# Fourteen weight loads of a six-stage kernel wait for a named place of a slot

### Which function is being tuned?

```python
x = x + L0_xattn(ln(x), ctx)   # x0: cross attention, 16 heads of 32
x = x + L0_attn(ln(x))         # a0: u = solve_triangular(I + L, v); o = softmax(q k) u
x = x + L0_ffn(ln(x))          # f0: down(silu(gate(x)) * up(x)), weights rounded to fp8
x = x + L1_xattn(ln(x), ctx)   # x1: as x0, other weights
x = x + L1_attn(ln(x))         # a1: causal attention with a bias by distance
x = x + L1_ffn(ln(x))          # f1: x @ (sign(w) * mean|w|).T + bias
```

### Which lines change?

Two tables name fourteen units. Before its load is issued, each of the nine in `BEHIND_SCORES` also waits for the scores of the named slot to be done, and each of the five in `BEHIND_SOLVE` for the first half of the last solve step of the named slot. The wait for the buffer stays as it was.

```diff
+BEHIND_SCORES = {"a0k": 1, "a0v": 2, "a0o": 3, "gate0": 4, "gate1": 5, "a1k": 25, "a1v": 26, "a1o": 27, "sign": 28}
+BEHIND_SOLVE = {"gate2": 9, "up0": 10, "up1": 12, "down0": 13, "up2": 14}
...
                 if j >= 2:
                     sp.wait_ge(w_ready, j - 1)
+                if name in BEHIND_SCORES:
+                    sp.wait_ge(score_mm, attn_index(BEHIND_SCORES[name]) + 1)
+                if name in BEHIND_SOLVE:
+                    sp.wait_ge(solve_mm, 2 * SOLVE_STEPS * (a0_index(BEHIND_SOLVE[name]) + 1) - 1)
                 dst = raw[:, j % 2, :]
```

### Where does the old version spend its time?

One profiled execution on the slowest core, in us unless ns is written; L12 is line 12 of the kernel. 1 busy time (PEld: TensorE's weight loads), 2 busy tenths in 40 slices (PEclk: granted clock), 3 DMA queues, 4 the chain that ended last, 5 costly groups with the idle time before them and its releaser, 6 DMA issues.

```text
span 750.9 us, 34010 instructions
## 1 busy us (share of the span) xinstructions
PE 700.1 (93%) x15588; PEld 581.7 (77%) x15588; DVE 551.1 (73%) x1039; ACT 278.4 (37%) x504; POOL 104.6 (14%) x193
## 2 busy tenths in 40 slices
PE   8899998979999999997999999999999999999965
PEld 6687887768777777775889998987877888877854
DVE  6798857867888877876495363559998787777764
ACT  4533334433534434344483342535434121221121
POOL 3211121120110210200001010101103011111121
PEclk9899999999999999999899999999999999999986
DMA  8333100010101001010130030102320000000001
GB/s 293 117 118 82 44 7 3 7 59 4 60 4 59 5 3 60 9 56 4 58 119 24 1 127 1 57 5 71 113 67 3 4 3 2 3 17 17 17 30 42
DMA packets 16654, 33.32 MB, mean 44 GB/s; under 512 B 2048, under 2 KB 2176, under 8 KB 16512
## 3 DMA queue, kind: packets, MB, share of 16 engines
q1 hardware_dynamic: 15856, 29.95, 11.8%
q0 software_dynamic: 512, 1.05, 0.7%
q10 hardware_dynamic: 144, 0.15, 0.1%
HBM read 29.05 MB, written 2.10 MB: 41 GB/s over the span
## 4 chain that ended last, share of the span: by engine, by line
PE 79%; DVE 9%; issue 6%; ACT 2%; POOL 1%; DMA 1%; SPq 0%; ACTq 0%; DVEq 0%; POOLq 0%
PE ps L1162 14%; PE ps L1166 12%; PE ps L1164 12%; PE ps L1521 11%; PE ps L1304 8%; PE ps L1392 7%; PE ps L1535 6%; PE ps L1196 3%; PE ps L1325 2%; PE ps L1294 2%; PE ps L1366 2%; PE ps L1335 1%; DVE stats L792 1%; DMA xres<-x 1%; DVE row_max L813 1%
## 5 line engine op out<-in xcount | busy, mean ns | idle before, releaser
L1162 PE MATMUL ps<-wt,a_hi 128*128 128x512 f32 x252 | 105.8, 420 | 0.8 <-issue 0.7
L1166 PE MATMUL ps<-wt,a_lo 128*128 128x512 f32 x252 | 101.1, 401 | 0.0
L1164 PE MATMUL ps<-wt,a_hi 128*128 128x512 f32 x252 | 100.3, 398 | 0.5 <-issue 0.5
L459 POOL TENSOR_SCALAR norm<-mean_var 128x1 f32<-128x1 f32 x48 | 11.9, 247 | 563.7 <-DVE mean_var L793 563.1
L1392 PEld LDWEIGHTS ps<-solve 32*32 32x32 f32 (+2 forms) x5120 | 65.8, 105 | 30.2 <-issue 21.8
L1392 PE MATMUL ps<-solve 32*32 32x64 f32 (+3 forms) x5120 | 74.0, 208 | 14.8 <-issue 9.1
L1521 PE MATMUL ps<-a_hi,wt 128*128 128x256 f32 x320 | 79.8, 290 | 1.5 <-issue 1.2
L1521 PE MATMUL ps<-a_lo,wt 128*128 128x256 f32 x320 | 79.1, 284 | 0.0
L550 ACT ACTIVATE ex<-sc 128x512 f32<-128x512 f32 x32 | 20.2, 631 | 147.0 <-DVE sc L814 147.0
L1521 PEld LDWEIGHTS ps<-a_hi,wt 128*128 128x128 f32 x320 | 61.5, 192 | 2.0 <-issue 1.3
L1521 PEld LDWEIGHTS ps<-a_lo,wt 128*128 128x128 f32 x320 | 61.8, 193 | 0.2
(11 more groups left out here) (136 smaller groups left out, 1459.8 us busy)
## 6 DMA issues: line engine op xcount, KB each, us to landing
raw<-gate_w SPq DMA_DIRECT2D x3, 1024.0 KB, 5.3
raw<-up_w SPq DMA_DIRECT2D x3, 1024.0 KB, 5.7
raw<-down_w SPq DMA_DIRECT2D x3, 1024.0 KB, 5.4
raw<-a_wqkv SPq DMA_DIRECT2D x3, 1024.0 KB, 5.3
raw<-x_wo SPq DMA_DIRECT2D x2, 1024.0 KB, 6.1
raw<-a_wo SPq DMA_DIRECT2D x2, 1024.0 KB, 5.2
out<-xres SPq DMA_DIRECT2D x8, 256.0 KB, 2.0
xres<-x SPq DMA_DIRECT2D x1, 1280.0 KB, 9.9
```

Source lines behind the costliest of these rows:

```text
L1162: nc.tensor.matmul(dst, hi(k), w_hi_of(k), start=(k == 0), stop=False)
L1164: nc.tensor.matmul(dst, hi(k), w_lo_of(k), start=False, stop=False)
L1166: last = nc.tensor.matmul(dst, lo(k), w_hi_of(k), start=False, stop=(k == nk - 1))
```

### How fast was the old version?

| | before |
|---|---|
| time, median of 3 (lowest, highest) | 749.96 us (749.69, 754.6) |
| the profiled execution: time, span | 752.65 us, 750.9 us |
| TensorE busy, matmuls | 700.1 us, 93% |
| VectorE, ScalarE busy | 551.1 us, 278.4 us |
| units of f0, issue of the load to landing (medians by matrix) | 5.3 to 5.7 us |
| last start of a gate load (gate2) | 158.4 us |
| mean granted TensorE clock | 0.974 |

### What did the forecast say?

The prediction took TensorE to set the time, its matmuls busy 93% of the span. Gaps of 1.70 + 3.20 + 2.4 + 1.42 + 1.29, about 10 us, taken as 8, gave 742 us, range 736.5 to 749.5.

### Faster or slower?

New time over old: 0.9855, so faster.

| | before | after |
|---|---|---|
| time, median (lowest, highest) | 750.47 us (749.69, 754.6), 4 runs | 739.66 us (737.72, 744.97), 4 runs |
| ratio to before, 95% interval | | 0.9855 [0.9815, 0.9894] |
| the profiled execution: time, span | 752.65 us, 750.9 us | 738.55 us, 736.7 us |
| TensorE busy, matmuls | 700.1 us | 692.5 us |
| mean granted TensorE clock | 0.974 | 0.986 |

The kernel is 10.8 us faster. A second timing of the same two kernels gave 741.89 us (7 runs) against 750.22 us (17 runs), ratio 0.9889 [0.9847, 0.9931], so 8.3 us.

A forecast was written before the change was run, and what follows sets the result against it.

The forecast's parts named there:

- The 3.20 us gap in slot 9 and another 2.4 us of slow products behind it: Solve step at 162.33, after gate2's load starts at 158.4: 3.20 us gap plus some 2.4 us of slower products would go.
- The 1.70 us gap behind gate0 goes: gate0's load starts at 59.80; the 1.70 us issue gap opening at 65.49 was claimed to go.
- The 1.42 us behind down0 and the 1.29 us behind up2 go: Issue gaps at 288.34 and 318.19, after loads at 282.84 and 317.51, read as instruction fetches queued behind them; both would go.
- the gap at 344.73: A 1.28 us gap with no load near it, which the prediction said would stay.
- The 1.0 and 1.4 us of the second cross attention may go: Two gaps in the chain of the second cross attention that may go too, making 12.4 us in all.
- Nothing new waits for data, some gap may reappear: Moved loads still land in 5.3 to 5.7 us, well ahead of use; some gap may reappear elsewhere, so 8 us was taken.
- The 8 us taken: The gain the prediction settled on, below its sum of about 10 us, as some gap may reappear elsewhere.
- the sum of 10 us: Claimed savings behind gate0, gate2, down0 and up2: 1.70 + 3.20 + 2.4 + 1.42 + 1.29, about 10 us.

### Why was the prediction right?

**The cause.** TensorE's instructions come by DMA in blocks, 123 in the run, 2.02 MB. The load of gate2, 1 MB, used to start 2.95 us before the fourth of the five solve steps of slot 9, and the block that this step needed arrived only as the load drained; TensorE stood still for 3.20 us after 76 of the step's 128 products. In all eight profiles (six kernels, two of them profiled twice) the 77th product follows the end of that block's packet by 1.34 to 1.47 us, whatever the gap. With the load moved behind the first half of the slot's last solve step, the same place shows 0.33 us, and the slot takes 29.20 us instead of 35.56 (in the other profiles 30.02 and 30.34 us with gate2 late, 35.26 and 35.48 us with gate2 put back). Put back alone, with the other thirteen waits kept, gate2 brought the gap back (3.07 and 2.66 us in two profiles) and the kernel to 748.24 us, against 741.89 us for the whole change and 750.22 us before. Moved alone, it gained 4.2 us (745.46 against 749.65). So this one load is worth 4 to 6 us of the 8 to 11 us that the change gained in two timings. A first timing with gate2 put back doesn't fit; see what stays open.

**Which part of a load hurts.** A 1 MB copy within HBM at the old place, with gate2 itself late, brought back a gap of 2.38 us at the same product. So it is the traffic, not writes to SBUF and not a wait for the weights; the copy was profiled once. The gap is also longer where the load starts shortly before the step: 1.80 us when 4.35 us ahead, 2.66 to 3.20 us when 2.81 to 3.21 us ahead. A load that starts earlier has drained further when the block is due: with 4.35 us the block's packet started 0.42 us behind the step's first product, with 2.81 to 3.21 us 1.24 to 1.72 us behind it.

**A block can be late with no load.** The gaps of 1.45, 1.14 and 1.29 us that the changed kernel has in the solve steps of slots 8, 13 and 14 end 1.31 to 1.35 us behind the end of a block's packet too, and no load runs beside them. In slot 9 the next block's packet starts 1.04 to 1.56 us behind the 77th product in all eight profiles, takes some 1 us, and is used some 1.4 us behind its end. By these three (an estimate) a block can be used at the earliest some 3.5 us behind the one before it, and 128 tiny products take 1.7 to 2.0 us: where they use a block up sooner, TensorE waits, and a load only makes the wait longer.

**What the Trainium skill says of it.** "Runtime: NRT & Kernel Launch", section "Instruction fetch mechanics", says that instruction memory is refilled in 16 KiB blocks and that a crossing costs little, since it is mostly hidden. The trace agrees on the block (2.02 MB in 123 packets is 16.4 KB each); the second half held at this crossing where no load was under way, 0.20 to 0.34 us against up to 3.20 us, and not everywhere without one: the gap of 1.45 us in slot 8 stands at a crossing with no load beside it.

**Step by step.**
- The 3.20 us gap in slot 9 and another 2.4 us of slow products behind it: right. Slot 9 lost 6.36 us, 5.6 were claimed: 2.87 us at the gap, 3.09 us behind it, 0.40 us ahead of it. Behind the gap the granted clock was 0.50 for 6.00 us, the 1.2 GHz level; after the gap of 1.80 us, in the kernel with the nine waits of cross attention alone, the same products ran at full speed. The length of one gap doesn't settle it: in slot 8 after, behind a gap of 1.45 us, the clock was 0.58 from 126.6 to 129.5 us.
- The 1.70 us gap behind gate0 goes: right. It is gone, and the stretch from the scores of tile 2 to the a0 stage is 1.60 us shorter in the profile. In the eight profiles the gap stands in the two with gate0 early (1.70 and 1.44 us) and in none of the six with it late, where the next block's gap is 0.46 to 0.83 us instead of 0.16 and 0.17.
- The 1.42 us behind down0 and the 1.29 us behind up2 go: wrong, 2.7 us of the sum, of which 0.3 us came. After the change gaps of 1.14 us (at 279.18) and 1.29 us (at 309.29) stand in the same steps of slots 13 and 14, while down0 now starts at 284.36 and up2 at 315.36, behind them. Over the eight profiles the gap in slot 13 is 1.42 to 1.97 us with down0 early and 1.14 to 1.42 us with it late, that in slot 14 1.02 to 1.56 us with up2 early and 1.01 to 1.57 us with it late. These gaps had followed a load and were not, or hardly, caused by it: they are waits for a block that comes late by itself. Before, the block's packet in slot 14 started at 316.91, ahead of up2's issue at 317.51. The step that failed was to count every gap that a load preceded; the gap at 344.73, with no load near, had warned of it.
- The 1.0 and 1.4 us of the second cross attention may go: half right. The gap of 1.01 us behind a1k went (the stage is 1.2 us shorter there), that of 1.40 us behind sign is still 1.07 us, and 0.23 to 1.12 us in the six profiles with sign late.
- Nothing new waits for data, some gap may reappear: right. No wait of TensorE for a weight appeared. The gap of slot 8 grew from 0.62 to 1.45 us, but not by the change as far as the profiles show: the other six have 1.17 to 1.72 us there, among them the kernel before with gate2 alone moved, which does the same as before up to slot 9.
- The 8 us taken were about what the two timings show (10.8 and 8.3 us), but not for all the reasons given: of the sum of 10 us, 2.4 us did not come, and 4.9 us of the profiled difference lie where no moved load acts (below), so that the number came out may be luck in part.

**What stays open.** 4.9 of the 14.2 us between the two profiled spans lie where no moved load acts: 1.4 us ahead of the scores of tile 2, and 3.5 us behind the scores of the last attention tile (38.9 us before, 35.4 us after, at a granted clock of 0.76 and 0.90 with the same three gaps in the chain). That this part is luck of the clock was not tested; it was 34.1 us in a second profile of the changed kernel and 37.2 us in one with gate2 put back. In the first timing with gate2 put back three executions without a profile took 735.63, 740.42 and 742.91 us, as fast as the changed kernel, where twelve of the second took 741.99 to 750.27 us; why is not known, nor whether they had the gap. How other traffic holds a block's packet up, in the DMA engines or at HBM, was not told apart. The other four loads of the solve stage were not tried alone, and the nine of cross attention gave 2.5 us with an interval that just holds no gain (ratio 0.9969, 0.993 to 1.0009).

### What carries over to other kernels?

A big transfer costs more than its queue shows when it runs while TensorE issues many tiny products, because the next block of instructions comes over the same DMA: look for "issue" gaps in the chain, see in the DMA view when the instruction packet landed, and start the transfer where long products follow. Not every gap behind a load is the load's: compare the same product in a profile where the load is elsewhere, before counting it. A prefetch that lands well ahead of its use can be started later at no price (here no wait for a weight appeared), and one wait on one load may bring half of the gain or more.

### What did the runs show of the hardware that was not expected?

A block can arrive late at no cost. After the change up1's load starts at 253.63, at the last solve step of slot 12, and its packets run from 254.67 to 258.63 us. The next instruction packet starts only then, 4.24 us behind the last block's first product, where 1.04 to 1.56 us is what slot 9 shows. The DMA view after, from 258 to 259 us:

```profile
q1 hardware_dynamic: 32, 0.04, 10.7%
q8 instruction: 1, 0.02, 5.9%
```

TensorE's waits after, from 254 to 270 us, have 0.4 us of issue in all, at 253.99, and the block of that gap had landed at 253.12, before the load was issued (waited for: us, times, longest):

```profile
PE ps L1398 <- ACT solve L607: 0.9, 1, 0.9
PE ps L1398 <- issue: 0.4, 1, 0.4
```

So what counts is not the late block but how much work TensorE still has when it is due: long products of some 0.24 us each there, 128 tiny ones in 2 us in slot 9. The second surprise is the price of a gap: the slot with 3.20 us of standing still took 6.36 us more, about half of it since the granted clock was 0.50 for the 6 us behind it.
